# Gated cross-attention with a coupled feed-forward on one core: context and input of the next batch transposed in slot 7, queries projected in slot 0 and keys in slot 1

## The chip, the core and the metric

The kernel runs on one core of a Trainium2 chip. The core has five engines that run side by side and meet at semaphores: TensorE (PE; matmuls and transposes), VectorE (DVE), ScalarE (ACT), GpSimd (POOL) and SyncE (SP, which here only issues DMA transfers). Each engine takes its instructions in program order; an instruction that waits for a semaphore holds back all that stand behind it on that engine. The metric is the device time of one execution in microseconds (us); lower is better.

## The reference

Eight batches of 256 rows and 256 columns. All is float32.

```python
def xattn(query, key, value, Wq, bq, Wk, bk, Wv, bv, Wo, bo):     # 16 heads of 16
    q, k, v = proj(query, Wq, bq), proj(key, Wk, bk), proj(value, Wv, bv)
    scores = jnp.einsum('bhqd,bhkd->bhqk', q, k) / jnp.sqrt(jnp.float32(D_K))
    p_attn = jax.nn.softmax(scores, axis=-1)
    x = jnp.einsum('bhqk,bhkd->bhqd', p_attn, v)
    return x.transpose(0, 2, 1, 3).reshape(B, S, HEADS * D_K) @ Wo.T + bo

x = x + jnp.tanh(g_xattn[0]) * xattn(_layernorm(x), ctx, ctx, ...)
x = x + jnp.tanh(g_ffn[0]) * ffn(_layernorm(x), ...)   # 3 cycles: a 4-layer net gives a coupling per row,
                                                       # out = out + coupling * twist(out)
```

## The kernel before, in words

The attention is a pipeline over the eight batches. `run_steps` makes steps 1 to 9; in step s five batches stand in five stages, named a to e: a = s is projected (queries, keys), b = s - 1 has its scores computed once to find each row's maximum, c = s - 2 has them computed again, transposed, for the exponential and the product with the values, d = s - 3 is normalised and goes through the output projection, e = s - 4 is transposed as the state of the feed-forward. Batches 0 and 1 are projected ahead of the steps. After step 9 comes the feed-forward of all batches, which the change doesn't touch.

A step has eight slots, j = 0 to 7. In each slot TensorE does the `scores` of one pair of head groups for b (line 581, "max product") and for c (line 589, "exp product"), interleaved, and then `times_values` (line 641) of the slot before. What a stage needs beside that is written by hand into certain slots, in the `step` function of every engine. VectorE's part of a slot is `max_of` (line 1197, two reductions), ScalarE's two exponentials (line 1020). The two score banks of each kind are freed by these, so TensorE can be about one slot ahead.

The scores work on stacks: `q_st` and `k_st` hold for each head the rows of the high and the low part of queries and keys (and the maxima), so that one matmul gives the sum of the products. Queries and keys come out of TensorE into PSUM; ScalarE writes the high part (`split_q`, `split_k`, line 930), VectorE the rest (`low_q`, `low_k`, line 1243), and SP copies them within SBUF into the stack of the batch: twelve copies of 128 KB per batch (line 308: four of q_hi, two of q_lo, four of k_hi, two of k_lo). There are three stacks in turn (ring). Slot 0 waits for all twelve of batch b:

```python
                if b and j == 0:
                    pe.wait_ge(stacked[b.ring], b.count_of_ring(STACKED))
                if c and j % 4 == 0:
                    pe.wait_ge(max_stored[j // 4], c.count(MAX_STORED, MAX_STORED))
```

The second wait is for the maxima of c: `split_max` on VectorE, a transpose on TensorE (`transpose_max`), a copy on ScalarE (`copy_max`) and two small transfers by SP (`store_max`, line 339) put them into the stack, the first half of the heads (max0) during the step in which the batch is b, the second half (max1) at the start of the next.

To be projected, batch a needs its context (`c_in`) and its normalised input (`xn`) transposed: `transpose_context` and `transpose_x` on TensorE, `copy_context` and `copy_x_t` on ScalarE, `split_context` on VectorE for the low part of the context. In this kernel they stand in slots 0 and 1 of step a, the query projection in slot 2, the key projection in slot 3. `xn` is made in the step before: statistics on VectorE (`input_statistics`, slot 2), scale and normalisation on GpSimd. Input and context are loaded by SP (`load`) two steps ahead.

Three PSUM banks (`misc`) serve all these side tasks in turn. `USES` lists for each bank the order of its users, and `free_bank` makes TensorE wait until the user before has been read.

Of the kernel before, what the change touches and what calls it, by code (L numbers as in the profile page):

```python
# [27 lines left out]
C = D // P  # L28
# [16 lines left out]
STAGES = "ABCDE"  # L45
# [29 lines left out]
class Step:  # L75
# [3 lines left out]
    def batch(self, stage):  # L79

        lag = STAGES.index(stage)
        if not 0 <= self.base - lag < B:
            return None
        return At(self.base - lag)
# [8 lines left out]
def build(nc, x, ctx_in, g_xattn, g_ffn, wq, bq, wk, bk, wv, bv, wo, bo,  # L93
          w1, b1, w2, b2, w3, b3, w4, b4, gw1, gb1, gw2, gb2, gw3, gb3, arange, out):
    with ExitStack() as stack:
# [3 lines left out]
        def sem(name):  # L99
# [153 lines left out]
            [("o_a", "D", o_normed, 2, 1), ("o_b", "D", o_normed, 2, 2), ("o_nt", "D", o_nt_copied, 1, 1), ("y", "D", x2_done, 1, 1)],  # L253
            [("c_t", "A", ct_lo_done, 1, 1), ("k", "A", k_lo_done, 2, 2), ("v", "B", v_done, 1, 1)],
            [("max1", "C", max_t_copied, 2, 2), ("x_t", "A", x_t_copied, 1, 1), ("q", "A", q_lo_done, 2, 2),
             ("max0", "B", max_t_copied, 2, 1), ("x2_t", "E", state_ready, 2, 2)],
# [37 lines left out]
        def _(sp):  # L294
# [74 lines left out]
            def step(st):  # L369
# [158 lines left out]
        def _(pe):  # L528
# [137 lines left out]
            def products(p, k):  # L666
# [5 lines left out]
                if n == 0:  # L672
                    pe.wait_ge(w1_split, 8)
                    pe.wait_ge(max_t_copied, 2 * (B - 2) + 2)
# [63 lines left out]
            def output_bias():  # L738

                pe.wait_ge(bv_repeated, C)  # L740
                pe.wait_ge(w_t_copied, 4)
                product(misc[0][:, 0:D], [(x2n[:, ci, 0:P], wqo[:, 1, ci, :]) for ci in range(C)]
# [41 lines left out]
            def step(st):  # L784
                a, b, c, d, e = (st.batch(x) for x in STAGES)
                a = a if st.base >= 2 else None
                for j in range(8):
# [49 lines left out]
            transpose_x(Step(0), At(0))  # L837
            transpose_context(Step(0), At(0))
# [4 lines left out]
            transpose_x(Step(1), At(1))  # L843
            transpose_weight(2, weight_bank[2])
            transpose_weight(3, weight_bank[3])
            transpose_context(Step(1), At(1))
# [53 lines left out]
        def _(act):  # L900
# [109 lines left out]
            def step(st):  # L1010
                a, b, c, d, e = (st.batch(x) for x in STAGES)
                a = a if st.base >= 2 else None
                for j in range(8):
# [8 lines left out]
                    if j == 0:  # L1022
                        if d:
                            copy_outputs(d, 1)
                        if a:
                            copy_context(a)
                        if c:
                            copy_max(c, 1, "max1")
                    if j == 1:
                        if a:  # L1030
                            copy_x_t(a)
                        if st.base == LAST:
                            copy_state(e, misc[bank_of("x2_t")])
                    if j == 2 and a:
                        split_q(a)
                    if j == 3:
                        if d:
                            copy_normed(d)
                        if a:
# [418 lines left out]
```

## Time and profile before

| | us |
|---|---|
| median of 3 runs | 339.33 (333.78 to 339.42) |
| the profiled execution's own time | 339.76 |
| its span in the profile | 337.6 |
| TensorE busy | 266.9 (79% of the span) |
| VectorE busy | 193.5 (57%) |
| ScalarE busy | 171.1 (51%) |
| GpSimd busy | 110.4 (33%) |
| mean granted TensorE clock | 0.87 of full speed |

How to read it: steps 1 to 9 take the stretch from 30.67 to about 258 us; the rest is the feed-forward. A granted clock of 1.00 is TensorE's level of 2.4 GHz, 0.50 that of 1.2 GHz. A line of a timeline names the start, the duration, the engine, the line of the kernel, the operation, what is written from what, and in brackets the idle time of the engine before it with what ended it. "SPq" is SP's own queue: the time in which SP issues a transfer.

### The profile page before, as it was taken

What the parts mean: (1) busy time and instruction counts of PE and PEld (TensorE: products, weight loads), DVE (VectorE), ACT (ScalarE), POOL (GpSimd) and SP (SyncE); (2) the same over time, 40 slices, a digit from 0 to 9 for tenths busy, and PEclk for the clock granted to TensorE, in tenths of its full rate; (3) what the DMA queues carried; (4) which work ended last, traced back from release to release, by engine and by line L of the source; (5) the groups of instructions that cost most, each with busy time, mean ns of one, the idle gap of its engine ahead of it and who ended that gap; (6) DMA issues with size and microseconds to landing.
All of it is one profiled execution on the core that took longest, in us unless ns stands there. A gap on an engine that the chain in (4) does not pass through costs nothing.

```text
span 337.6 us, 5571 instructions
## 1 busy us (share of the span) xinstructions
PE 266.9 (79%) x1916; PEld 179.5 (53%) x1916; DVE 193.5 (57%) x477; ACT 171.1 (51%) x364; POOL 110.4 (33%) x151
## 2 busy tenths in 40 slices
PE   2861369929967978986995995997997898999970
PEld 1651256616745755754663673674655585566530
DVE  6451757944874864773773674746112032988746
ACT  2340005615644654663564564647566644566683
POOL 7100430910331332323314005006509159990000
PEclk9995557976997995996997898999897997999995
DMA  7199971891590690591193095000000000000015
GB/s 188 62 135 160 124 168 64 104 88 38 98 121 4 130 122 4 116 122 16 34 123 38 2 132 59 4 4 1 2 2 0 2 0 0 0 3 0 3 62 187
DMA packets 24571, 21.28 MB, mean 63 GB/s; under 512 B 3776, under 2 KB 24512, under 8 KB 24544
## 3 DMA queue, kind: packets, MB, share of 16 engines
q1 hardware_dynamic: 23440, 20.26, 39.5%
q10 hardware_dynamic: 576, 0.52, 0.6%
q8 instruction: 16, 0.26, 0.4%
q0 software_dynamic: 528, 0.14, 0.3%
q14 instruction: 11, 0.09, 0.1%
HBM read 5.97 MB, written 2.10 MB: 24 GB/s over the span
## 4 chain that ended last, share of the span: by engine, by line
PE 50%; DMA 17%; SPq 17%; DVE 6%; ACT 5%; issue 4%; DVEq 1%; POOL 0%; ACTq 0%
SPq L308 14%; DMA k_st<-k_lo 14%; PE bank L684 8%; PE bank L713 7%; PE bank L551 7%; PE bank L581 6%; PE bank L641 6%; PE bank L545 5%; PE bank L704 3%; PE bank L662 3%; SPq L339 3%; PE bank L589 2%; DMA q_st<-max_t 2%; PE bank L722 2%; DVE neg_max L1197 1%
## 5 line engine op out<-in xcount | busy, mean ns | idle before, releaser
L1197 DVE TENSOR_REDUCE neg_max<-bank 128x2 f32<-128x512 f32 x128 | 82.3, 685 | 63.9 <-PE bank L581 63.9
L1020 ACT ACTIVATE probs<-bank 128x512 f32<-128x512 f32 x128 | 69.6, 599 | 48.6 <-PE bank L589 48.6
L581 PE MATMUL bank<-k_st,q_st 48*128 48x256 f32 x256 | 53.8, 355 | 43.1 <-DMA k_st<-k_lo 33.4
L581 PEld LDWEIGHTS bank<-k_st,q_st 48*128 48x128 f32 x256 | 39.0, 225 | 60.0 <-DMA k_st<-k_lo 36.5
L589 PE MATMUL bank<-q_st,k_st 50*128 50x256 f32 x256 | 51.1, 335 | 2.1 <-ACT probs L1020 2.1
L641 PE MATMUL bank<-probs,v_sl 128*32 128x256 f32 x512 | 45.8, 433 | 0.6 <-ACT probs L1020 0.6
L589 PEld LDWEIGHTS bank<-q_st,k_st 50*128 50x128 f32 x256 | 36.9, 210 | 5.6 <-issue 3.0
L441 POOL TENSOR_TENSOR var_eps<-mean_var_all,eps 128x2 f32<-128x2 f32 x8 | 1.6, 195 | 97.0 <-DVE mean_var_all L1238 97.0
L441 POOL TENSOR_TENSOR var_eps<-mean_var,eps 128x2 f32<-128x2 f32 x8 | 1.6, 195 | 88.7 <-DVE mean_var L1221 88.7
L713 PE MATMUL bank<-v_sl,w_sb 128*128 128x512 f32 x48 | 23.7, 616 | 1.8 <-ACT v_sl L938 1.2
L487 POOL TENSOR_SCALAR xr<-x,mean_var_all,rstd_all 128x256 f32<-128x256 f32 x16 | 21.5, 1352 | 0.0
L551 PE MATMUL bank<-x_t,wqo 128*128 128x256 f32 x64 | 17.5, 421 | 0.0
L478 POOL TENSOR_SCALAR x2n<-x,mean_var_all,rstd_all 128x256 f32<-128x256 f32 x14 | 17.0, 1225 | 0.7
L1227 DVE SCALAR_TENSOR_TENSOR x<-bank,tanh_g,x_b 128x512 f32<-128x512 f32 x8 | 5.9, 743 | 19.1 <-PE bank L551 19.1
L492 POOL TENSOR_SCALAR tw<-xr 128x128 f32<-128x128 f32 x32 | 16.6, 541 | 0.7
L641 PEld LDWEIGHTS bank<-probs,v_sl 128*32 128x32 f32 x512 | 10.6, 113 | 10.5 <-issue 2.5
L1250 DVE RECIPROCAL rden<-bank 128x16 f32<-128x16 f32 x16 | 4.1, 253 | 21.0 <-PE bank L662 21.0
L938 ACT ACTIVATE v_sl<-bank,b_sb 128x512 f32<-128x512 f32 x24 | 15.2, 685 | 0.8 <-PE bank L704 0.7
L551 PE MATMUL bank<-wqo,o_nt 128*128 128x256 f32 x64 | 15.2, 381 | 0.0
L945 ACT ACTIVATE probs<-bank,b_sb 128x512 f32<-128x512 f32 x12 | 8.2, 687 | 13.5 <-PE bank L713 13.5
L551 PEld LDWEIGHTS bank<-x_t,wqo 128*128 128x128 f32 x64 | 12.6, 207 | 4.4 <-issue 2.8
L987 ACT CAST max_t<-bank 32x128 fp32r<-32x128 f32 x16 | 4.0, 253 | 21.4 <-PE bank L652 21.3
(184 smaller groups left out, 529.0 us busy)
## 6 DMA issues: line engine op xcount, KB each, us to landing
q_st<-q_hi SPq DMA_DIRECT2D x32, 128.0 KB, 4.2
k_st<-k_hi SPq DMA_DIRECT2D x32, 128.0 KB, 6.6
x_in<-in_x_dram SPq DMA_DIRECT2D x8, 256.0 KB, 2.9
c_in<-in_ctx_dram SPq DMA_DIRECT2D x8, 256.0 KB, 3.5
q_st<-q_lo SPq DMA_DIRECT2D x16, 128.0 KB, 5.5
k_st<-k_lo SPq DMA_DIRECT2D x16, 128.0 KB, 6.6
out_dram<-x SPq DMA_DIRECT2D x8, 256.0 KB, 2.2
q_st<-max_t SPq DMA_DIRECT2D x32, 8.0 KB
```

The source lines that it names most:

```text
L308: sp.dma_start(stack[at.ring][first:first + DK, :, :].bitcast(FP32), part[:, at.u, c, :].bitcast(FP32)).then_inc(stacked[at.ring], 16)
L478: last = nc.gpsimd.tensor_scalar(x2n[:, t, :], x2[:, d.n(), t, :], mean_all[:, d.n(), t:t + 1], rstd_all[:, d.n(), t:t + 1], ALU.subtract, ...
L487: last = nc.gpsimd.tensor_scalar(xr[:, b, t, :], x2[:, b, t, :], mean_all[:, b, t:t + 1], rstd_all[:, b, t:t + 1], ALU.subtract, ALU.mult)
L545: last = nc.tensor.transpose(psum[:, c * S + t * P:c * S + (t + 1) * P], src[:, t, c * P:(c + 1) * P], ident[:, :])
L551: last = nc.tensor.matmul(psum, lhs_t, rhs, start=(i == 0), stop=(i == len(pairs) - 1))
L581: return nc.tensor.matmul(s1_bank[i][:, t * S:(t + 1) * S], q_st[b.ring][rows, j, t * P:(t + 1) * P], k_st[b.ring][rows, j, :], start=True ...
L589: return nc.tensor.matmul(st_bank[e][:, i * S:(i + 1) * S], k_st[c.ring][rows, 2 * g + i, t * P:(t + 1) * P], q_st[c.ring][rows, 2 * g + i ...
L641: last = nc.tensor.matmul(pv_bank[SLOT * i:SLOT * (i + 1), g % 2 * S:(g % 2 + 1) * S], v_sl[:, c.u, t, 4 * g + i, :], probs[:, j % 2, 2 * ...
L684: last = nc.tensor.matmul(uv_psum(n)[:, :], x_part[p % 2][ci][:, k // TC, k % TC * P:(k % TC + 1) * P], w_part[:, ci, :], start=(i == 0), ...
L713: last = nc.tensor.matmul(l2_bank[:, :], w2_sb[:, ci, :], h1[n % 2][:, ci, :], start=(ci == 0), stop=(ci == C - 1))
L1020: nc.scalar.activation(probs[:, j % 2, 2 * e_row:2 * e_row + 2, :].rearrange("p i s -> p (i s)"), st_bank[e_row][:, :], ACT.Exp, scale=DK ...
L1197: nc.vector.tensor_reduce(neg_max[:, j // 4, i, j % 4, :], s1_bank[i][:, :].rearrange("p (t s) -> p t s", t=TC), AX.X, ALU.max, negate=Tru ...
```

## The change

Stage N is added ahead of A: in step s it is batch s + 1. Context and input of that batch are transposed at the end of slot 7 of the step before, and copied by ScalarE there; queries are projected in slot 0 and keys in slot 1 of step a. Also moved: o_a, o_b (the outputs' transposes) go to slots 1 and 2, the state's transposes from slot 6 to slot 5, both halves of the value projection to slot 5, and `input_statistics` from slot 2 to slot 3. On SP, `load` moves behind the stack copies and the first half of the maxima behind `load`. The order of the users of the three banks follows. The core of the diff (what follows it in the other engines is told in words above):

```diff
-STAGES = "ABCDE"
+STAGES = "NABCDE"
...
 # SP
                 if a:
+                    stack_queries(a)
+                    stack_keys_hi(a)
+                    stack_keys_lo(a)
                     if a.base + 2 < B:
                         load(At(a.base + 2))
-                    stack_queries(a)
-                    stack_keys_hi(a)
                 if b:
                     store_max(b, 0)
-                if a:
-                    stack_keys_lo(a)
...
 # TensorE
                     if j == 0:
+                        if c:
+                            if c.base == 1:
+                                pe.wait_ge(wo_bv_added, 1)
+                            transpose_max(st, c, 1, "max1")
                         if a:
-                            transpose_context(st, a)
+                            project_q(st, a)
+                    if j == 1:
                         if d:
-                            if d.base == 0:
-                                pe.wait_ge(wo_bv_added, 1)
                             transpose_outputs(st, d, 0)
-                        if c:
-                            transpose_max(st, c, 1, "max1")
-                    if j == 1:
                         if a:
-                            transpose_x(st, a)
-                        if d:
-                            transpose_outputs(st, d, 1)
+                            project_k(st, a)
...
-                    if j == 2 and a:
-                        project_q(st, a)
-                    if j == 3:
-                        if d:
-                            transpose_normed(st, d)
-                        if a:
-                            project_k(st, a)
+                    if j == 2 and d:
+                        transpose_outputs(st, d, 1)
+                    if j == 3 and d:
+                        transpose_normed(st, d)
...
-                    if j == 5 and b:
-                        project_v(st, b, 0)
-                    if j == 6:
-                        if e and st.base < LAST:
+                    if j == 5:
+                        if e and st.base < B:
                             transpose_state(st, e)
                         if b:
-                            project_v(st, b, 1)
+                            for t in range(TC):
+                                project_v(st, b, t)
+                    if j == 6 and st.base == B:
+                        transpose_state(st, e)
+                    if j == 7 and n:
+                        transpose_context(st, n)
+                        transpose_x(st, n)
```

SP's queue around step 4 (batch 4 goes into ring 1, q_st_50 and k_st_53; q_st_51 is that of batch 2, q_st_49 that of batch 3). Before:

```order
L339 DMA q_st_51<-max_t 2x8x128 x2
L297 DMA x_in<-in_x_dram 128x2x256
L301 DMA c_in<-in_ctx_dram 128x2x256
L308 DMA q_st_50<-q_hi 16x8x256 x4
L308 DMA q_st_50<-q_lo 16x8x256 x2
L308 DMA k_st_53<-k_hi 16x8x256 x4
L339 DMA q_st_49<-max_t 2x8x128 x2
L308 DMA k_st_53<-k_lo 16x8x256 x2
```

and with the change (its lines are numbered one higher):

```order
L340 DMA q_st_51<-max_t 2x8x128 x4
L309 DMA q_st_50<-q_hi 16x8x256 x4
L309 DMA q_st_50<-q_lo 16x8x256 x2
L309 DMA k_st_53<-k_hi 16x8x256 x4
L309 DMA k_st_53<-k_lo 16x8x256 x2
L298 DMA x_in<-in_x_dram 128x2x256
L302 DMA c_in<-in_ctx_dram 128x2x256
L340 DMA q_st_49<-max_t 2x8x128 x4
```

The two loads moved from ahead of the stack copies to behind them, and the max0 transfer of batch 3 (two of the last row's four; the other two are its max1 in the next step) from between the keys to the end.

VectorE in slots 1 to 4 of step 4 (neg_max is `max_of`, ct_lo `split_context`, rden and o_n `norm_outputs`, stats and mean_var `input_statistics`, max_parts `split_max`). Before:

```order
L1197 TENSOR_REDUCE neg_max<-bank 128x2 x2
L1250 RECIPROCAL rden<-bank 128x16
L1254 TENSOR_TENSOR o_n<-bank,rden 128x2x128
L1216 BN_STATS stats<-x_in 128x6 x2
L1221 BN_AGGR mean_var<-stats 128x2 x2
L1197 TENSOR_REDUCE neg_max<-bank 128x2 x2
L1243 SCALAR_TENSOR_TENSOR q_lo<-bank,bqk,q_hi 128x256 x2
L1208 CAST max_parts<-neg_max 128x2x8
L1210 TENSOR_TENSOR max_parts<-neg_max,max_parts 128x2x8
L1197 TENSOR_REDUCE neg_max<-bank 128x2 x2
L1243 SCALAR_TENSOR_TENSOR k_lo<-bank,bqk,k_hi 128x256 x2
```

and with the change:

```order
L1243 SCALAR_TENSOR_TENSOR q_lo<-bank,bqk,q_hi 128x256 x2
L1250 RECIPROCAL rden<-bank 128x16
L1254 TENSOR_TENSOR o_n<-bank,rden 128x2x128
L1197 TENSOR_REDUCE neg_max<-bank 128x2 x2
L1250 RECIPROCAL rden<-bank 128x16
L1254 TENSOR_TENSOR o_n<-bank,rden 128x2x128
L1243 SCALAR_TENSOR_TENSOR k_lo<-bank,bqk,k_hi 128x256 x2
L1197 TENSOR_REDUCE neg_max<-bank 128x2 x2
L1216 BN_STATS stats<-x_in 128x6 x2
L1221 BN_AGGR mean_var<-stats 128x2 x2
L1208 CAST max_parts<-neg_max 128x2x8
L1210 TENSOR_TENSOR max_parts<-neg_max,max_parts 128x2x8
```

low_q and low_k now stand in slots 1 and 2 beside both norms, and the statistics directly ahead of the max_parts of max0.

ScalarE from slot 7 of step 3 to slot 1 of step 4 (probs are the exponentials, o_t the outputs, max_t `copy_max`), with the change:

```order
L1020 ACTIVATE probs<-bank 128x512 x2
L971 CAST ct_hi<-bank 128x512
L975 COPY x_t<-bank 128x512
L1020 ACTIVATE probs<-bank 128x512 x2
L991 COPY o_t<-bank 128x512
L987 CAST max_t<-bank 32x128
L930 ACTIVATE q_hi<-bank,bqk 128x256 x2
```

Before, ct_hi stood between o_t and max_t, x_t in slot 1 and q_hi in slot 2. The high part of the queries is now the last of slot 0.

## Rows read from the trace of the kernel before

**Rows 1.** The page's chain that ended last, by engine and line, shares of the span

```profile
SPq L308 14%; DMA k_st<-k_lo 14%; PE bank L684 8%; PE bank L713 7%; PE bank L551 7%; PE bank L581 6%; PE bank L641 6%; PE bank L545 5%; PE bank L704 3%; PE bank L662 3%; SPq L339 3%; PE bank L589 2%; DMA q_st<-max_t 2%; PE bank L722 2%; DVE neg_max L1197 1%
```

**Rows 2.** Waits between 76 and 209 us: who waited for whom, us, times, longest

```profile
PE bank L581 <- DMA k_st<-k_lo: 25.2, 6, 6.1
```

**Rows 3.** Timeline of TensorE, start us, us: first score matmul of steps 2, 3, 4, 8

```profile
49.92 0.55 PE L581 MATMUL bank<-k_st,q_st 48*128 48x256 f32 x1 [2.66 <-DMA q_st<-max_t]
...
76.07 0.58 PE L581 MATMUL bank<-k_st,q_st 48*128 48x256 f32 x1 [6.07 <-DMA k_st<-k_lo]
...
102.98 0.54 PE L581 MATMUL bank<-k_st,q_st 48*128 48x256 f32 x1 [4.24 <-DMA k_st<-k_lo]
...
208.47 0.38 PE L581 MATMUL bank<-k_st,q_st 48*128 48x256 f32 x1 [3.64 <-DMA k_st<-k_lo]
```

**Rows 4.** Timeline of TensorE in step 4: first scores of slots 1 to 7, last values

```profile
106.88 0.38 PE L581 MATMUL bank<-k_st,q_st 48*128 48x256 f32 x1
...
109.16 0.38 PE L581 MATMUL bank<-k_st,q_st 48*128 48x256 f32 x1
...
112.33 0.38 PE L581 MATMUL bank<-k_st,q_st 48*128 48x256 f32 x1
...
115.58 0.38 PE L581 MATMUL bank<-k_st,q_st 48*128 48x256 f32 x1
...
118.77 0.38 PE L581 MATMUL bank<-k_st,q_st 48*128 48x256 f32 x1
...
120.91 0.38 PE L581 MATMUL bank<-k_st,q_st 48*128 48x256 f32 x1
...
123.44 0.39 PE L581 MATMUL bank<-k_st,q_st 48*128 48x256 f32 x1
...
124.12 0.64 PE L641 MATMUL bank<-probs,v_sl 128*32 128x256 f32 x8
```

**Rows 5.** Chain of waits in step 4: start us, us, what

```profile
110.48 1.94 PE bank L551 x8
...
113.36 0.60 SPq L308
...
122.41 5.79 DMA k_st<-k_lo
```

**Rows 6.** Chain of waits in step 2

```profile
59.58 0.60 SPq L308
...
68.11 7.92 DMA k_st<-k_lo
```

**Rows 7.** Windows: PE, PEld, DVE, ACT, POOL busy (x), then PEclk, DMA share, GB/s

```profile
115.00:126.00 11.00, 9.76 (x95) 6.61 (x93) 8.39 (x19) 6.88 (x17) 3.43 (x6) 1.00 1.10 136
...
127.00:128.00 1.00, 0.00 (x0) 0.00 (x0) 0.00 (x0) 0.00 (x0) 1.00 (x3) 0.50 0.01 2
128.20:133.20 5.00, 4.96 (x31) 3.52 (x33) 1.97 (x4) 2.51 (x5) 0.33 (x1) 0.50 0.00 0
...
135.40:137.20 1.80, 1.80 (x19) 1.20 (x20) 1.38 (x3) 1.23 (x3) 0.00 (x0) 1.00 0.85 277
```

**Rows 8.** Timeline of VectorE and GpSimd in step 4, slots 2 to 4

```profile
110.91 0.25 DVE L1250 RECIPROCAL rden<-bank 128x16 f32<-128x16 f32 x1
...
112.34 0.25 DVE L1221 BATCH_NORM_AGGREGATE mean_var<-stats 128x2 f32<-128x6 f32 x2
112.87 1.29 DVE L1197 TENSOR_REDUCE neg_max<-bank 128x2 f32<-128x512 f32 x2 [0.28 <-PE bank L581]
...
113.83 2.43 POOL L456 TENSOR_SCALAR xn<-x_in,mean_var,rstd 128x256 f32<-128x256 f32 x2
...
114.08 0.87 DVE L1243 SCALAR_TENSOR_TENSOR q_lo<-bank,bqk,q_hi 128x256 fp32r<-128x256 f32 x2
...
115.16 0.45 DVE L1210 TENSOR_TENSOR max_parts<-neg_max,max_parts 128x16 fp32r<-128x16 f32 x1
```

More of the change, by code:

```diff
@@ L79, in batch @@
     def batch(self, stage):
-        lag = STAGES.index(stage)
+        lag = STAGES.index(stage) - 1
         if not 0 <= self.base - lag < B:
@@ L252, in build @@
         USES = [
[L253 to L256, printed above, removed]
+            [("max1", "C", max_t_copied, 2, 2), ("o_a", "D", o_normed, 2, 1), ("o_b", "D", o_normed, 2, 2),
+             ("o_nt", "D", o_nt_copied, 1, 1), ("y", "D", x2_done, 1, 1)],
+            [("k", "A", k_lo_done, 2, 2), ("v", "B", v_done, 1, 1), ("c_t", "N", ct_lo_done, 1, 1)],
+            [("q", "A", q_lo_done, 2, 2), ("max0", "B", max_t_copied, 2, 1), ("x2_t", "E", state_ready, 2, 2),
+             ("x_t", "N", x_t_copied, 1, 1)],
         ]
@@ L741, in output_bias @@
                 pe.wait_ge(w_t_copied, 4)
+                pe.wait_ge(max_t_copied, 2)
                 product(misc[0][:, 0:D], [(x2n[:, ci, 0:P], wqo[:, 1, ci, :]) for ci in range(C)]
@@ L784, in step @@
             def step(st):
-                a, b, c, d, e = (st.batch(x) for x in STAGES)
+                n, a, b, c, d, e = (st.batch(x) for x in STAGES)
                 a = a if st.base >= 2 else None
@@ L836, in _ @@
             transpose_weight(1, weight_bank[1])
-            transpose_x(Step(0), At(0))
-            transpose_context(Step(0), At(0))
+            transpose_x(Step(-1), At(0))
+            transpose_context(Step(-1), At(0))
             pe.wait_ge(w_t_copied, 2)
@@ L842, in _ @@
             project_k(Step(0), At(0))
-            transpose_x(Step(1), At(1))
+            transpose_x(Step(0), At(1))
             transpose_weight(2, weight_bank[2])
             transpose_weight(3, weight_bank[3])
-            transpose_context(Step(1), At(1))
+            transpose_context(Step(0), At(1))
             project_q(Step(1), At(1))
@@ L1010, in step @@
             def step(st):
-                a, b, c, d, e = (st.batch(x) for x in STAGES)
+                n, a, b, c, d, e = (st.batch(x) for x in STAGES)
                 a = a if st.base >= 2 else None
@@ L1024, in step @@
                             copy_outputs(d, 1)
-                        if a:
-                            copy_context(a)
                         if c:
                             copy_max(c, 1, "max1")
+                        if a:
+                            split_q(a)
                     if j == 1:
                         if a:
-                            copy_x_t(a)
+                            split_k(a)
                         if st.base == LAST:
                             copy_state(e, misc[bank_of("x2_t")])
[L1034 to L1039, printed above, removed]
-                            split_k(a)
+                    if j == 3 and d:
+                        copy_normed(d)
                     if j == 4:
@@ L1045, in step @@
                             copy_max(b, 0, "max0")
+                    if j == 5 and e and st.base < B:
+                        copy_state(e, misc[bank_of("x2_t")])
                     if j == 6 and b:
                         copy_values(b)
-                    if j == 7 and e and st.base < LAST:
+                    if j == 7 and n:
+                        copy_context(n)
+                        copy_x_t(n)
+                    if j == 7 and st.base == B:
                         copy_state(e, misc[bank_of("x2_t")])
@@ L1282, in step @@
             def step(st):
-                a, b, c, d, e = (st.batch(x) for x in STAGES)
+                n, a, b, c, d, e = (st.batch(x) for x in STAGES)
                 a = a if st.base >= 2 else None
@@ L1291, in step @@
                         max_of(b, j)
-                    if j == 0 and d:
-                        norm_outputs(d, 0)
-                    if j == 1 and a:
+                    if j == 0 and a:
                         split_context(a)
+                    if j == 1:
+                        if a:
+                            low_q(a)
+                        if d:
+                            norm_outputs(d, 0)
                     if j == 2:
@@ L1298, in step @@
                             norm_outputs(d, 1)
-                        if st.base + 1 < B:
-                            input_statistics(At(st.base + 1))
-                    if j == 3 and a:
-                        low_q(a)
-                    if j == 4 and a:
-                        low_k(a)
+                        if a:
+                            low_k(a)
+                    if j == 3 and n:
+                        input_statistics(n)
                     if j == 5 and d:
```

2 lines of the change are left out of this document (1 added, 1 removed).

## The prediction

> **What bounds the kernel now.** I read the chain that ended last first. Beside TensorE's own lines it holds two that are no arithmetic: the issues of the stack copies on SP, 14% of the span, and the landing of the last of them, k_lo, another 14% [rows 1]. The waits say where this bites: in the stretch from 76 to 209 us TensorE stood six times before the first score matmul of a step (line 581), until k_lo had landed, 25.2 us in all [rows 2]. The starts of the steps give their length: step 2 begins at 49.92, step 3 at 76.07, step 4 at 102.98, step 8 at 208.47 [rows 3], so 26.4 us for each of the six from 2 to 7 (158.55 / 6).
>
> The chain inside step 4 shows why k_lo is late. The query projection stands in slot 2 and ends at 112.4; ScalarE evicts q_hi; SP issues the first copy at 113.36; the last copy is issued at 122.41 and lands 5.79 later, at 128.20 [rows 5]. So the stack needs 14.84 us from its first issue, and the first issue comes 10.38 us after the step's start. It is the data that fills these 14.84 us: between 115 and 126 the DMA engines are at full share with 136 GB/s [rows 7], and 12 copies of 128 KB are 1.57 MB, 11.6 us at that rate; some 1.6 us pass before the data flows and some 2 after it. TensorE meanwhile finishes slot 7 at 124.76 [rows 4] and idles 3.4 us.
>
> The idle time costs a second time. The granted clock is 0.50 from 127 on and stays so in 128.2 to 133.2, when the engine is busy again, whereas it is 1.00 in 115 to 126 [rows 7]. A slot 0 that starts in this state is dear: in step 4 it takes 3.90 us (102.98 to 106.88), and slot 1 with about as much work takes 2.28 [rows 3, 4].
>
> **The change part by part.** No arithmetic is added or removed. Every count of matmuls, copies and transfers stays; they move.
>
> *The queries two slots earlier.* I count from T0, the first score matmul of a step, at full clock. A slot without extras is 1.32 (slot 7, 123.44 to 124.76); slot 2 with the query projection 3.17; slot 3 with four transposes and the key projection 3.25; slot 4 with the transposed maxima and project_y 3.19; slot 5 with half of the values 2.14; slot 6, which has the state's transposes beside the other half, 2.53, so four transposes are 0.39 and half the values 0.82 [rows 4]. The new slot 0 holds scores, values, one small transpose and the query projection: 3.3. In the present step q_hi was issued 113.36 - 112.42 = 0.94 after its projection [rows 5], so the first copy goes out at T0 + 4.3 instead of T0 + 10.4. Queries and keys now follow one another on SP without the two maxima between; the DMA engines are the limit either way, so I keep 14.9: k_lo lands at T0 + 19.2.
>
> *The loads behind the stacks.* Input and context of two batches on (512 KB) now stand on SP's queue after the stack copies and before the first half of the maxima, max0, which the next step's slot 0 waits for. These loads run at 277 GB/s in 135.4 to 137.2 [rows 7], 1.8 us. If they hold max0 up, it lands at T0 + 19.2 + 1.8 = T0 + 21.0 in steps 2 to 5; steps 6 and 7 have no loads. The Trainium skill (DMA: Bandwidth & Descriptors, section Queues, rings and completion order) says that each DMA engine takes a ring's descriptors in order and that a completion count lands only after that engine's earlier writes; by that rule the small max0 transfer pays the loads in full, the 21.0. No run yet shows a load between a stack and max0.
>
> *TensorE's own step.* New slots: 3.3; 3.25; 1.32 + 0.39 = 1.7 for slots 2 and 3; 3.2; 1.32 + 0.39 + 1.64 = 3.35; slot 6 empty, 1.5 with the two maxima (1.29 [rows 8]) that pace it; 1.32 + 0.78 + 0.1 = 2.2. Sum 20.2.
>
> *VectorE in slots 1 to 4.* It gets more work per short slot, in program order. From the rows of step 4: two maxima 1.29; low_q 0.87 and low_k the same; one norm_outputs with the statistics 1.68 (110.91 to 112.59), of which the norm is 0.7; low_q plus split_max 1.45 (114.16 to 115.61), so split_max about 0.7 [rows 8]. Slot 1's maxima start at T0 + 3.8 and end at 5.1; low_q to 6.0; norm to 6.7. Slot 2 begins at 6.55, its maxima end at 8.4, the second norm waits for its transposes and ends at 9.2; low_k to 10.1. Slot 3's maxima therefore end at 11.4 and not at 10.3; the statistics, moved here, to 12.4; split_max to 13.1. TensorE reaches the transpose of max0 in slot 4 at about 12 and waits a microsecond for it, after most of another at the slot's start. Slot 5 begins at 15.1 instead of 13.2. I add 1.9: **22.2 us** a step. Below, the cost is nothing if VectorE keeps up (then the DMA bound of 21.0 decides); above, I take 1.4 more, another late norm and low_k.
>
> The transposes of the next batch in slot 7 need its xn. GpSimd takes 3.7 from the statistics to the end of xn (112.59 to 116.26 [rows 8]); T0 + 12.4 + 3.7 = 16.1, and slot 7 asks for it at about 21. Hidden with 5 us to spare. The copies of ct_hi and x_t reach into the next slot 0 by under 1 us, beside 1.3 us of scores and values: hidden.
>
> *The clock.* With 22.2 of work against 21.0 of DMA no idle time is left between steps, so I expect 1.00 there, from step 4 on.
>
> **The sum**, against this execution's 339.76 (span 337.6). Step 2 still starts at 49.92, behind the weight loads, at the lower level. Its slot 0 holds scores, 0.68 (123.44 to 124.12 [rows 4]), the small transpose, 0.1, and 1.94 of projection [rows 5], 2.72 in all, times 1.71 (3.90 / 2.28): 4.7. So its first copy goes at 55.6 instead of 59.58. Its k_lo needed 68.11 + 7.92 - 59.58 = 16.45 from the first issue [rows 6]: landed at 72.1, max0 at 73.9, the start of step 3. Step 2 has little other work, so TensorE idles some 3 us before and step 3 probably starts low once more: slot 0 costs 3.3 × 0.71 = 2.3 more. Step 3 ends at 73.9 + 22.2 + 2.3 - 0.4 (no state to transpose yet) = 98.0. Steps 4, 5, 6: 3 × 22.2, 164.6. Step 7 has no next batch, 0.8 of transposes and some of the statistics less: 21.0, so step 8 starts at 185.6 instead of 208.47. That is 22.9. Step 8's first slot no longer starts low: an estimate of 0.6 less. 339.76 - 23.5 = 316.3; the median of the runs shown is 339.33, 0.4 lower, so 316. What follows step 8 doesn't change.
>
> **The rivals.**
> *A: VectorE keeps up and step 3 starts at full clock.* The slots of the present kernel show hardly a wait of TensorE for the maxima, which speaks for it; the bunching in slots 1 to 4 against it. A step is then 21.0 (DMA): 5 × 1.2 and 2.3 less, 308.
> *B: max0 behind the loads becomes the bound.* If the loads move no faster than the stacks (136 GB/s, 3.9 us), max0 lands at T0 + 23.1: 2.1 more in step 2 and 0.9 in each of 3 to 5, and with a wait after each step the lower level may return in one or two of them, 2.3 each: 321 (2.1 + 2.7) to 326. Against it stands the 277 GB/s. This is the case in which the rule of the skill named above counts most.
> *C: nothing gained.* The stack still decides, because the copies start earlier but land as late. That would need 6 us more for the same 1.57 MB; the DMA engines show no traffic in the first 5 us of a step (0 GB/s in 128.2 to 133.2 [rows 7]), so there is room. 335 to 340.
> *D: slower.* The transposes of x in slot 7 wait for xn, which passes VectorE's slot 3 and GpSimd. It decides once xn is later than my count by the 5 us to spare and the 3.9 gained per step, 9 us in all; at 10 us late a step is 27.3, six steps 164 instead of 158.6: 345. The wait for xn at its present place in slot 1 doesn't show it, and GpSimd is idle most of that time.
>
> **How the numbers follow.** My forecast, a step of 21.6 to 23.2, has 0.53 (its own range 313 to 322); A 0.2; B 0.18; C 0.05; D 0.04. 316 is the forecast's. The range goes from A's 308 to B's upper end, 326. Two per cent, 6.8 us, is about what a measurement of this kernel can tell from no change; the forecast, A and B are beyond it: faster 0.91, same 0.05, slower 0.04.
>
> **What would show it.** First issue of the stack 4.3 after T0, k_lo landed near T0 + 19; no wait of line 581 for k_lo from step 4 on; clock 1.00 across the starts of steps 5 to 8; steps of 22.2, with a pause of TensorE before the transpose of max0 in slot 4 ended by max_parts. Wrong if line 581 waits for max_t at slot 0 (B), if slot 7 waits for xn (D), or if the steps are 21 (A).

## The result and the profile after

The changed kernel takes 307.08 us (median of 4 runs, 303.21 to 309.43) against 338.53 (333.78 to 339.42) of the kernel before: a ratio of 0.907 [0.878, 0.937]. The profiled execution took 308.02, its span is 305.9. On another chip the same kernel took 307.39 (6 runs) against 337.87 (11 runs), ratio 0.911 [0.906, 0.916]; the profile of an execution there (304.61, span 302.5) is called the second profile below. Ratios and intervals are taken over the runs within 1.5% of the fastest of their kernel, medians over all runs.

The page of the kernel after: engines, granted clock in 40 slices, the chain by line.

```profile
span 305.9 us, 5570 instructions
...
PE 255.9 (84%) x1916; PEld 171.5 (56%) x1916; DVE 189.3 (62%) x477; ACT 170.8 (56%) x364; POOL 111.7 (37%) x151
...
PEclk9995556999999999999999999998979989999995
...
PE bank L551 17%; PE bank L684 8%; PE bank L581 8%; DVE neg_max L1197 8%; PE bank L713 7%; PE bank L641 7%; PE bank L545 5%; PE bank L704 3%; PE bank L589 3%; PE bank L662 3%; DMA k_st<-k_lo 3%; SPq L309 2%; PE bank L722 2%; DVE stats L1216 1%; PE bank L652 1%
```

The 28% of the chain that lay in issuing and landing the stack [rows 1] are down to 5%, those of one stack ahead of step 1 (issued from 15.12 on, landed at 30.30). From the eighth slice to the 27th, from 53.5 us to the end of step 8, the clock stays at 9 or more. The waits of TensorE, columns as in [rows 2], between 71 and 179 us:

```profile
PE bank L581 <- issue: 3.4, 7, 1.2
...
PEld bank L652 <- DVE max_parts L1210: 3.2, 5, 0.7
```

The 25.2 us of waiting for k_lo [rows 2] are gone. What is left at the first scores of a step is small, and the second line is new: the transpose of max0 waits for VectorE. The starts of steps 2, 3, 4 and 8, timeline of TensorE (beside [rows 3]):

```profile
50.26 0.58 PE L581 MATMUL bank<-k_st,q_st 48*128 48x256 f32 x1
...
71.80 0.35 PE L581 MATMUL bank<-k_st,q_st 48*128 48x256 f32 x1 [1.16 <-issue]
...
93.23 0.35 PE L581 MATMUL bank<-k_st,q_st 48*128 48x256 f32 x1 [0.22 <-issue]
...
178.48 0.35 PE L581 MATMUL bank<-k_st,q_st 48*128 48x256 f32 x1 [0.36 <-ACT probs L1020]
```

Step 8 starts 30.0 us earlier. Steps 5, 6 and 7 start at 114.78, 136.33 and 157.87, so a step takes 21.5 where it took 26.4. One step (step 5: starts of slots 0, 3 and 4, the transpose of max0 in slot 4, starts of slots 5 and 7, start of step 6):

```profile
114.78 0.38 PE L581 MATMUL bank<-k_st,q_st 48*128 48x256 f32 x1
...
123.05 0.38 PE L581 MATMUL bank<-k_st,q_st 48*128 48x256 f32 x1
...
125.36 0.35 PE L581 MATMUL bank<-k_st,q_st 48*128 48x256 f32 x1 [0.41 <-issue]
...
127.20 0.28 PE L652 MATMUL bank<-ident,max_parts 128*32 128x128 f32 x1 [0.22 <-DVE max_parts L1210]
...
129.19 0.38 PE L581 MATMUL bank<-k_st,q_st 48*128 48x256 f32 x1
...
133.74 0.35 PE L581 MATMUL bank<-k_st,q_st 48*128 48x256 f32 x1
...
136.33 0.38 PE L581 MATMUL bank<-k_st,q_st 48*128 48x256 f32 x1
```

VectorE in the same stretch is what TensorE waits for in slots 3 and 4. From the maxima of slot 2 to split_max it has no idle time:

```profile
121.76 1.29 DVE L1197 TENSOR_REDUCE neg_max<-bank 128x2 f32<-128x512 f32 x2 [0.56 <-PE bank L581]
123.16 0.26 DVE L1250 RECIPROCAL rden<-bank 128x16 f32<-128x16 f32 x1
123.45 0.42 DVE L1254 TENSOR_TENSOR o_n<-bank,rden 128x256 f32<-128x256 f32 x1
123.79 0.86 DVE L1243 SCALAR_TENSOR_TENSOR k_lo<-bank,bqk,k_hi 128x256 fp32r<-128x256 f32 x2
124.58 1.27 DVE L1197 TENSOR_REDUCE neg_max<-bank 128x2 f32<-128x512 f32 x2
125.77 0.74 DVE L1216 BATCH_NORM_STATS2 stats<-x_in 128x6 f32<-128x256 f32 x2
126.59 0.25 DVE L1221 BATCH_NORM_AGGREGATE mean_var<-stats 128x2 f32<-128x6 f32 x2
126.75 0.14 DVE L1208 CAST max_parts<-neg_max 128x16 fp32r<-128x16 f32 x1
126.97 0.18 DVE L1210 TENSOR_TENSOR max_parts<-neg_max,max_parts 128x16 fp32r<-128x16 f32 x1
```

SP in step 5 (start and time of the issues), and the median from issue to landing of k_lo in 114 to 137:

```profile
118.99 2.52 SPq L309 DMA_DIRECT2D q_st<-q_hi  x4
...
125.43 1.25 SPq L309 DMA_DIRECT2D k_st<-k_lo  x2
...
k_st<-k_lo SPq DMA_DIRECT2D x2, 128.0 KB, 7.6
```

The first copy goes out 4.21 after the step's start (118.99 - 114.78); the second k_lo is issued at about 126.07 and lands at about 133.7, 18.9 after the start and 2.6 before the next step. Windows of the kernel after, columns as in [rows 7]: what follows the pause ahead of step 3, and all that stands behind step 8's start:

```profile
71.80:76.00 4.20, 4.20 (x41) 2.84 (x41) 2.89 (x5) 2.61 (x7) 1.27 (x2) 1.00 0.01 2
...
178.48:306.00 127.52, 108.82 (x667) 69.37 (x667) 64.85 (x195) 76.88 (x162) 53.99 (x67) 0.93 0.05 18
```

### The profile page after: what moved, and what is told of

It is laid out like the page before. It is cut to its first block, busy times and chain, and to the rows that moved or that the text cites. A ratio compares the mean times of both kernels' runs of the same rounds, so it can differ in the third digit from the quotient of the medians.

```text
span 305.9 us, 5570 instructions
## 1 busy us (share of the span) xinstructions
PE 255.9 (84%) x1916; PEld 171.5 (56%) x1916; DVE 189.3 (62%) x477; ACT 170.8 (56%) x364; POOL 111.7 (37%) x151
## 4 chain that ended last, share of the span: by engine, by line
PE 66%; DVE 17%; ACT 4%; DMA 4%; issue 3%; DVEq 3%; SPq 2%; POOL 0%; ACTq 0%
PE bank L551 17%; PE bank L684 8%; PE bank L581 8%; DVE neg_max L1197 8%; PE bank L713 7%; PE bank L641 7%; PE bank L545 5%; PE bank L704 3%; PE bank L589 3%; PE bank L662 3%; DMA k_st<-k_lo 3%; SPq L309 2%; PE bank L722 2%; DVE stats L1216 1%; PE bank L652 1%
## 5 line engine op out<-in xcount | busy, mean ns | idle before, releaser
L1020 ACT ACTIVATE probs<-bank 128x512 f32<-128x512 f32 x128 | 70.7, 604 | 28.2 <-PE bank L589 28.0
L581 PE MATMUL bank<-k_st,q_st 48*128 48x256 f32 x256 | 51.9, 334 | 22.1 <-DVE neg_max L1197 8.5
L581 PEld LDWEIGHTS bank<-k_st,q_st 48*128 48x128 f32 x256 | 35.5, 202 | 42.0 <-DVE neg_max L1197 18.6
L589 PE MATMUL bank<-q_st,k_st 50*128 50x256 f32 x256 | 50.0, 318 | 2.1 <-ACT probs L1020 2.1
L641 PE MATMUL bank<-probs,v_sl 128*32 128x256 f32 x512 | 41.5, 396 | 0.6 <-ACT probs L1020 0.6
L589 PEld LDWEIGHTS bank<-q_st,k_st 50*128 50x128 f32 x256 | 33.7, 189 | 5.6 <-issue 3.0
L487 POOL TENSOR_SCALAR xr<-x,mean_var_all,rstd_all 128x256 f32<-128x256 f32 x16 | 21.5, 1349 | 0.0
L478 POOL TENSOR_SCALAR x2n<-x,mean_var_all,rstd_all 128x256 f32<-128x256 f32 x14 | 18.1, 1299 | 0.7
L641 PEld LDWEIGHTS bank<-probs,v_sl 128*32 128x32 f32 x512 | 10.1, 108 | 9.6 <-ACT probs L1020 1.1
L456 POOL TENSOR_SCALAR xn<-x_in,mean_var,rstd 128x256 f32<-128x256 f32 x12 | 14.6, 1221 | 0.6
L987 ACT CAST max_t<-bank 32x128 fp32r<-32x128 f32 x16 | 4.1, 257 | 18.3 <-PE bank L652 18.1
L713 PEld LDWEIGHTS bank<-v_sl,w_sb 128*128 128x128 f32 x48 | 8.1, 189 | 10.8 <-issue 6.7
```

Of the source, the lines that this page charges most:

```text
L478: last = nc.gpsimd.tensor_scalar(x2n[:, t, :], x2[:, d.n(), t, :], mean_all[:, d.n(), t:t + 1], rstd_all[:, d.n(), t:t + 1], ALU.subtract, ...
L487: last = nc.gpsimd.tensor_scalar(xr[:, b, t, :], x2[:, b, t, :], mean_all[:, b, t:t + 1], rstd_all[:, b, t:t + 1], ALU.subtract, ALU.mult)
L581: return nc.tensor.matmul(s1_bank[i][:, t * S:(t + 1) * S], q_st[b.ring][rows, j, t * P:(t + 1) * P], k_st[b.ring][rows, j, :], start=True ...
L589: return nc.tensor.matmul(st_bank[e][:, i * S:(i + 1) * S], k_st[c.ring][rows, 2 * g + i, t * P:(t + 1) * P], q_st[c.ring][rows, 2 * g + i ...
L641: last = nc.tensor.matmul(pv_bank[SLOT * i:SLOT * (i + 1), g % 2 * S:(g % 2 + 1) * S], v_sl[:, c.u, t, 4 * g + i, :], probs[:, j % 2, 2 * ...
L713: last = nc.tensor.matmul(l2_bank[:, :], w2_sb[:, ci, :], h1[n % 2][:, ci, :], start=(ci == 0), stop=(ci == C - 1))
```

## The experiments

All ratios are against the kernel before, on the same chip.

**The clock alone.** Kernel before, with filler products on TensorE after slot 7, so that it doesn't idle while it waits for k_lo.

```diff
+                if 2 <= st.base < B:
+                    if d:
+                        pe.wait_ge(x2_done, d.count(1, 1))
+                    for _ in range(5 if st.base == 2 else 3):
+                        nc.tensor.matmul(misc[0][:, :], ident[:, :], wqo..., start=True, stop=True)
```

> The kernel before with filler: behind slot 7 of steps 2 to 7 TensorE does 5 (step 2) or 3 (steps 3 to 7) extra 128x512 products into a bank that nobody reads, about 1 us each, in the time in which it otherwise waits for k_lo. Output unchanged. Theory (the idle time costs a second time, through the granted clock): the clock stays 1.00 over the step starts, slots 0 and 1 of steps 3 to 8 take 2.3 each instead of up to 4.28 and 3.3, together some 13 us less: 326 us; what is left of the wait for k_lo hardly changes, as the whole step moves. Rival (the lower clock costs nothing, slots 0 and 1 are paced by VectorE and ScalarE): 338 to 340.

Measured: 324.62 us, ratio 0.967 [0.961, 0.973]. Start of steps 3 and 4, and the window up to the start of step 8:

```profile
76.00 0.38 PE L581 MATMUL bank<-k_st,q_st 48*128 48x256 f32 x1 [1.83 <-DMA k_st<-k_lo]
...
99.91 0.38 PE L581 MATMUL bank<-k_st,q_st 48*128 48x256 f32 x1 [1.33 <-DMA k_st<-k_lo]
...
71.00:195.22 124.22, 117.72 (x1006) 76.56 (x1005) 85.06 (x194) 70.24 (x156) 38.15 (x48) 1.00 0.60 82
```

k_lo still ends the wait before each of steps 3 to 8, but the granted clock is 1.00 throughout and the step has gone from 26.4 to 23.5 to 24.0, because queries and keys are projected sooner in a fast slot 0. So the lower level alone cost 3.3% of 336.7, 11 us, more than a third of the change's gain. It is no longer paid either once TensorE stops waiting.

**SP's order alone.** Kernel before, with the changed order on SP and nothing else.

```diff
-                    if a.base + 2 < B:
-                        load(At(a.base + 2))
                     stack_queries(a)
                     stack_keys_hi(a)
+                    stack_keys_lo(a)
+                    if a.base + 2 < B:
+                        load(At(a.base + 2))
                 if b:
                     store_max(b, 0)
-                if a:
-                    stack_keys_lo(a)
```

> The kernel before with SP's order alone as in the change: stack copies, then the loads of input and context, then max0. Queries and keys stay in slots 2 and 3. Theory (max0 pays for the loads ahead of it in the queue): slot 0 of steps 3 to 6 waits for max0 instead of k_lo, 1.5 to 1.8 us later: about 6 us more, 345. Rival (a small transfer isn't held by the loads, and k_lo issued 1.4 us earlier lands earlier): 330 to 338.

Measured: 343.93 us, ratio 1.025 [1.017, 1.032]. The start of step 4, and the chain that ends there (start, us, what):

```profile
105.07 0.55 PE L580 MATMUL bank<-k_st,q_st 48*128 48x256 f32 x1 [5.69 <-DMA q_st<-max_t]
...
88.36 0.59 SPq L308
...
96.51 0.61 SPq L297
...
98.41 6.56 DMA q_st<-max_t
```

In this step the first copy is issued at 88.36; max0 lands at 104.97, 16.61 after it, where the stack alone needed 14.84 [rows 5]; in this very step the last k_lo, issued at 95.85, landed 7.3 later, at about 103.15. The two 256 KB loads ahead of the small transfer cost it 1.8 us, the price in the prediction. The rule of the Trainium skill named there (DMA: Bandwidth & Descriptors, section Queues, rings and completion order) agrees with this: the second load, issued at 97.16, landed 7.7 later, at about 104.8, and the 8 KB behind it at 104.97. The order on SP is thus a loss of 7 us by itself; it gained nothing in the change.

**SP's order put back.** The changed kernel with the order on SP as it was before (the diff above the other way round).

> The changed kernel with SP's order alone put back: loads ahead of the stack copies, max0 between the two keys. Theory (the projections in slots 0 and 1 are the gain; the order on SP is worth little, since VectorE and TensorE set the step at 21.5 and the stack still lands before): 305 to 310, the same as the changed kernel's 307. Rival (SP's order is a needed half: k_lo stands behind a max0 that isn't there before slot 4, and lands after slot 7): waits for k_lo of 1 to 3 us per step come back with the lower clock, 315 to 330.

Measured: 306.86 us, ratio 0.914 [0.907, 0.921]: the same as the change, steps 4 to 6 of 21.55. With the stack issued 6 us earlier, neither order is on the path of steps 4 to 7. Loads ahead of the stack cost nothing here, and in the change loads ahead of max0 cost no more than the pause of 1.16 us before step 3.

**A shorter stack.** Eight copies instead of twelve, in the kernel before and in the changed one. These kernels leave out the second pair of copies of k_hi and both copies of k_lo, so their scores lack those products; TensorE's work is the same.

```diff
-        STACKED = 16 * 6 * C
+        STACKED = 16 * 4 * C
...
-                stack_part(at, k_st, 1, k_hi)
...
-                stack_part(at, k_st, 2, k_lo)
```

> The kernel before with 8 stack copies per batch instead of 12: the second copy of k_hi and both of k_lo are left out, so the scores lack those products; all else stays. Theory (the data of the copies sets the end of a step): 1.05 MB need some 11 us from the first issue at T0 + 10.4, so the stack lands at T0 + 21.4, about when TensorE is through; the wait and the low clock both go: steps of 21 to 21.8, 305 to 311 us in all, about as with the change. Rival (another wait stands right behind it, so that the copies are not what the step is worth): above 320.

> The changed kernel with 8 stack copies per batch instead of 12 (the second of k_hi and both of k_lo are left out, so the scores lack those products). Theory (the transfers are hidden in the changed kernel, apart from the end of step 2): steps 3 to 7 stay at 21.55, step 2 ends 1.2 us earlier: 305 to 307. Rival (the copies still pace the steps, by a wait that the profile puts on another engine): 300 or below.

Measured: in the kernel before 298.0 us, ratio 0.881 [0.871, 0.891], steps of 19.99 to 20.57 from step 3 on and no wait for the stack from step 4 on. That is lower than expected, in part because the shorter stacks ahead of the steps let step 1 start at 26.42 instead of 30.67. In the changed kernel 303.8, ratio 0.896 [0.890, 0.902], with steps 4 to 6 still of 21.56 (starts 88.43, 109.99, 131.55): its gain lies ahead of step 1, which starts at 25.11 instead of 30.34 after shorter stacks. So the stack bounded the kernel before and doesn't bound a step of the changed one from step 4 on. The first run shows one thing more: the old distribution over the slots would itself need a microsecond less per step than the new one, if it had not to wait. The new order pays that for its early stack, and the next runs ask on which engine.

**VectorE.** In the changed kernel, first the statistics alone moved from slot 3 to slot 4, then also low_k from slot 2 to slot 3.

```diff
                             norm_outputs(d, 1)
-                        if a:
-                            low_k(a)
-                    if j == 3 and n:
+                    if j == 3 and a:
+                        low_k(a)
+                    if j == 4 and n:
                         input_statistics(n)
```

> The changed kernel with input_statistics moved from slot 3 to slot 4 of VectorE, behind the maxima there; nothing else. Output unchanged. Theory (the 1.0 us by which a step of the changed kernel, 21.55, is longer than the 20.55 of the kernel before with short stacks, is VectorE's bunching in slots 1 to 4): split_max is ready 1 us earlier, slot 4 falls from 3.83 to about 3.2, slot 3 stays at 2.31; steps of 20.9 to 21.0: 303. Rival (slot 4 is long because of ScalarE's late exponentials or the bank, not because of split_max): 307.

> The changed kernel with low_k moved from slot 2 to slot 3 and input_statistics from slot 3 to slot 4 of VectorE, each behind the maxima of its slot. Output unchanged. Theory: slots 3 and 4 fall to 1.8 and 3.2, so TensorE alone would make steps of 20.4; but max0 behind the loads lands at about T0 + 20.9 in steps 2 to 5, so these end at 20.9 with a wait for max_t in slot 0, and only steps 6 and 7 at 20.4: 302 to 303. Rival (the loads don't hold max0 up by that much, the transfers have slack): 20.4 in all steps, 300 or below.

Measured: the statistics alone 307.22 us, ratio 0.905 [0.900, 0.911], against the expectation. Its slot 4 takes 3.50 instead of 3.83 and its steps 20.9 to 21.2, as meant: steps 3 to 7 together took 105.17 instead of 106.68. But in the profiled execution slot 0 of step 2 took 4.64 instead of 3.19, at a clock of 0.53, and step 3 started at 72.72 instead of 71.80; that ate much of the gain. With low_k moved too 305.58, ratio 0.902 [0.896, 0.908], 3 more than expected: starts of steps 3 to 6, and the window around the first of them:

```profile
71.11 0.35 PE L581 MATMUL bank<-k_st,q_st 48*128 48x256 f32 x1 [1.98 <-issue]
...
94.25 0.35 PE L581 MATMUL bank<-k_st,q_st 48*128 48x256 f32 x1 [1.32 <-issue]
...
115.19 0.35 PE L581 MATMUL bank<-k_st,q_st 48*128 48x256 f32 x1 [0.25 <-issue]
...
136.20 0.35 PE L581 MATMUL bank<-k_st,q_st 48*128 48x256 f32 x1 [0.34 <-issue]
...
70.00:75.00 5.00, 3.89 (x22) 2.52 (x23) 2.71 (x6) 1.82 (x4) 3.13 (x6) 0.66 0.03 2
```

Slots 2, 3 and 4 now take 1.82, 1.82 and 3.36: VectorE keeps up. But the steps end at 20.94 and 21.01 with a short pause behind each of them, though TensorE has less to do. That is the T0 + 21.0 that the prediction gave for max0 behind the loads. The profile names no releaser there, so the next run takes the suspected one away.

**VectorE, and max0 ahead of the loads.** The kernel of the run before, with `store_max(b, 0)` between the stack and `load`.

```diff
                     stack_keys_lo(a)
-                    if a.base + 2 < B:
-                        load(At(a.base + 2))
                 if b:
                     store_max(b, 0)
+                if a and a.base + 2 < B:
+                    load(At(a.base + 2))
```

> As a_dve, and on SP the transfer of max0 ahead of the two loads instead of behind them. Output unchanged. Theory: now nothing but the stack, landed at T0 + 19.2, and max0 right behind it are on the queue; steps of 20.4, and step 2 ends 1.2 earlier, as its end waited for max0: 299 to 300, 2 to 3 us below a_dve. Rival (max0 wasn't held): the same as a_dve.

Measured: 300.47 us, ratio 0.887 [0.882, 0.893]. Starts of steps 4, 5 and 6:

```profile
91.85 0.38 PE L581 MATMUL bank<-k_st,q_st 48*128 48x256 f32 x1
...
112.45 0.38 PE L581 MATMUL bank<-k_st,q_st 48*128 48x256 f32 x1
...
133.05 0.38 PE L581 MATMUL bank<-k_st,q_st 48*128 48x256 f32 x1
```

Steps of 20.60 with no pause between them, and step 3 (71.22) starts after 0.28 us instead of the 1.98 us pause and at a clock of 1.00. This shows that the pauses of the run before came from max0 standing behind the loads. The last load need not have landed for it: in step 4 of that run the second load, issued at 108.08, landed 7.3 later, at about 115.4, and step 5 had begun at 115.19. Run again beside the changed kernel on one chip:

> The changed kernel as it is, beside a_dve_sp on the same chip: 304 to 309.

> The kernel of a_dve_sp again, beside the changed kernel on the same chip. Theory (VectorE's order and max0 behind the loads are worth 1 us in each of five steps): 5 to 6 us below a_again, 300 to 302. Rival (the difference between the two so far is that of two chips): within 2 us of a_again.

Measured: 301.42 (6 runs), ratio 0.895 [0.891, 0.899], and 307.39 for the changed kernel, ratio 0.911 [0.906, 0.916]: 6.0 us better, the fastest version with the full computation, and faster than both kernels.

**One slot later.** The changed kernel with the queries in slot 1 and the keys in slot 2, on TensorE, ScalarE and VectorE.

```diff
                     if j == 0:
...
-                        if a:
-                            project_q(st, a)
                     if j == 1:
...
                         if a:
-                            project_k(st, a)
+                            project_q(st, a)
...
-                    if j == 2 and d:
-                        transpose_outputs(st, d, 1)
+                    if j == 2:
+                        if d:
+                            transpose_outputs(st, d, 1)
+                        if a:
+                            project_k(st, a)
```

> The changed kernel with the query projection in slot 1 and the key projection in slot 2, with their evictions and low parts one slot later on ScalarE and VectorE; the transposes of the next batch stay in slot 7 and SP's order stays. Output unchanged. Theory (the end of a step is the first issue of the stack + 14.9 + 1.8 for the loads, as soon as that is later than the engines are through): first issue at T0 + 6.0 instead of T0 + 4.2, max0 at T0 + 22.7; steps 3 to 5 of 22.5 to 22.7, steps 6 and 7, without loads, 21 to 21.6; in all 4 to 6 us more than the changed kernel: 311 to 313. Rival (a slot more or less doesn't matter once the transposes are out of the way): 307.

Measured: 319.95 us, ratio 0.951 [0.945, 0.956], 8 more than expected. Start of step 4 and its first 6 us:

```profile
98.01 0.35 PE L581 MATMUL bank<-k_st,q_st 48*128 48x256 f32 x1 [2.03 <-issue]
...
98.00:104.00 6.00, 5.99 (x42) 3.90 (x43) 3.76 (x7) 2.66 (x6) 1.56 (x3) 0.72 0.01 3
```

In step 5, at full clock, the first copy goes out 6.19 after the start, and 6.19 + 14.9 + 1.8 = 22.89; the step took 22.94. In step 4 the slots 0 and 1 ran partly at the lower level, the first copy went out only at 7.76, and 7.76 + 16.7 = 24.46; the step took 24.36. So the wait (here one of max0 behind the loads) and the clock add up: the pause ahead of step 4 was followed by the lower level, the slow projection delayed the stack, and the step took 1.4 us more than step 5. The expectation had the sum of the wait but not that. A loop that keeps itself going isn't shown: the pause behind the slow step 4 was 1.21, the one behind step 5, at full clock, 1.36. Nor is step 4 all of the 8 us: step 2 took 26.07, where it took 21.54 in the changed kernel (23.47 in its second profile), and the stretch behind step 8's start 129.6 instead of 127.4 (124.4). It is the wait of the prediction's case B, but not for B's reason: the sums above come out with 1.8 for the loads and not B's 3.9, and the stack is 2 us later.

## Why the prediction was right or wrong

The forecast was 316 us, the range 308 to 326; the measured 307.08 lies 0.9 below its low end. Direction and mechanism were right; the sum was 8.3 us too high against the profiled 308.02, and 11.7 against the second profile. Where these stand, start by start (each rounded):

| term | predicted | measured | second profile |
|---|---|---|---|
| start of step 3 | 73.9 | 71.80 | 70.94 |
| step 3 | 24.1 | 21.43 | 21.86 |
| steps 4 to 6 | 3 × 22.2 | 64.64 | 64.66 |
| step 7 | 21.0 | 20.61 | 20.61 |
| from step 8 on | 130.7 | 129.5 | 126.5 |

**The first issue at T0 + 4.3: right** (4.21). **k_lo at T0 + 19.2: right** (about 18.9), and with it that the wait of line 581 goes and the clock stays at 1.00.

**max0 behind the loads, T0 + 21.0: right as a price**, hidden in the change itself, whose step of 21.55 is longer. It is seen bare in the kernel with SP's order alone (16.61 against 14.84) and in the kernel with VectorE relieved (steps of 20.94 and 21.01, which became 20.60 once max0 went first).

**TensorE's own step of 20.2: 0.4 low.** The kernel with neither wait takes 20.60. The largest single difference is slot 7 with the eight transposes, 2.59 (133.74 to 136.33 in the changed kernel) against 2.2.

**VectorE's 1.9: the step that failed in size.** The order of events was right: VectorE is behind by slot 3, and TensorE waits in slots 3 and 4. But each piece is a little shorter when VectorE runs without idle time: the second norm ended 9.1 after T0 and not 9.2, low_k 9.9 and not 10.1, the statistics 12.1 and not 12.4, and split_max took 0.4 instead of 0.7 and ended at 12.4 and not 13.1. Slot 5 began 14.41 after T0 instead of 15.1; behind it 7.14 were left, as predicted (22.2 - 15.1). That is the whole difference between 22.2 and 21.55 (the prediction's own terms, 20.2 and 1.9, add to 22.1). Against the 20.60 of the kernel with neither wait, VectorE's part was 0.95 and not 1.9; TensorE's 0.4 in the other direction hid part of that error, which was luck.

**The low slot 0 of step 3: the step that failed by itself.** The prediction let TensorE idle some 3 us before step 3 and then pay 2.3 for a slot 0 at the lower level. The pause was 1.16 us, because VectorE's slots stretched step 2 and TensorE was through later; in the second profile, where slot 0 of step 2 was slow too, there was none. The granted clock behind it was 1.00 in both, so nothing of the 2.3 was paid for the clock. Step 3 was 2.7 and 2.2 shorter than predicted, of which VectorE's size explains about 0.7. The term itself exists: with VectorE relieved and slot 0 of step 2 as fast as in the first profile (3.18), the pause was 1.98, the clock 0.66 in 70 to 75, and slot 0 of step 3 took 4.74. Starts of step 3 and windows of slot 0 of step 2 and of step 3's first 5 us, second profile:

```profile
70.94 0.35 PE L581 MATMUL bank<-k_st,q_st 48*128 48x256 f32 x1
...
47.47:52.85 5.38, 4.80 (x19) 3.22 (x19) 2.92 (x11) 1.99 (x5) 0.00 (x0) 0.56 0.03 8
70.94:76.00 5.06, 4.49 (x42) 2.91 (x41) 3.96 (x9) 2.88 (x7) 1.41 (x2) 1.00 0.02 3
```

**The start of step 3: another part of the miss, not the same in both profiles.** The prediction let slot 0 of step 2 run wholly at the lower level, 4.7. In the first profile the clock rose inside it (0.68 in 51 to 52, 1.00 in 52 to 55), the slot took 3.19, and the first copy went out at 54.42 instead of 55.6; from there the start of step 3 took 17.4 instead of 18.3. But that is not how the kernel always runs: in the second profile the same slot took 5.38 at a clock of 0.56, in four of the variants 4.62 to 4.65, in the one with VectorE relieved 3.18. The 4.7 was a fair size. Step 3 started early in the second profile because step 2 had already begun at 47.47 instead of 50.26.

**Step 8 and behind it: 0.6 was predicted, 1.8 came** (129.5 against 131.3), and 4.8 in the second profile. Slots 0 to 6 of step 8 gave 1.1 of it in both, slot 0 alone 1.5 (1.61 instead of 3.11). The rest, 0.6 and 3.5 from slot 7 of step 8 to the end, differs from one execution to the next, and no term of the change explains it: the granted clock from step 8's start on was 0.91 in the kernel before, 0.93 in the first profile and 0.95 in the second.

**The range.** Its low end was case A's 308, whose two parts (steps at the floor of 21.0, step 3 at full clock) were right to think of. What happened in the first profile was half of the one, all of the other, and an earlier end of step 2 that no case held. Had the low end allowed for the latter, it would have been 306 (308 - 2.1). The four runs of the first measurement lie between 303.21 and 309.43, so that the median came 0.9 below the range and not inside it is within what one execution differs from the next; that the forecast itself was some 8 us too high is not.

**The rivals.** A came nearest, though by another sum. B didn't occur in a step of the changed kernel from step 4 on; its wait, at a price of 1.8 and not 3.9, did in two neighbours, the old order with SP's part alone and the queries one slot later. C fell with the first issue and the landing. D did not occur: in step 5 the statistics end at 126.84, xn at 130.53, and slot 7 asks for it only at 135.80, 21.0 after T0 as predicted; its rows on GpSimd and TensorE:

```profile
128.10 2.43 POOL L456 TENSOR_SCALAR xn<-x_in,mean_var,rstd 128x256 f32<-128x256 f32 x2
...
135.80 0.60 PE L545 MATMUL bank<-ident,xn 128*128 128x128 f32 x4
```

It stays open why the clock rises early in slot 0 of step 2 in one execution and late in another (3.19 and 5.38 in two executions of the changed kernel). The profile names no releaser for the pause before step 3. The second load, ahead of max0 on the queue, was issued at 62.84 and landed 8.9 later, at about 71.7, and step 3 began at 71.80; that points to max0, as in the variant with VectorE relieved, where moving it showed it. The other moves of the change (the outputs' and the state's transposes, both halves of the values in slot 5) were not run by themselves.

```profile
62.84 0.49 SPq L302 DMA_DIRECT2D c_in<-in_ctx_dram  x1
...
c_in<-in_ctx_dram SPq DMA_DIRECT2D x1, 256.0 KB, 8.9
```

## What to carry to other kernels

Price a recurring wait with the clock that it costs behind it: here 25 us of waiting cost another 11, and where the work slowed behind a pause is what the next wait hangs on, the step gets longer by it (24.36 us instead of 22.94 with the queries one slot later). Bring the producers of a long transfer to the front of the step, put the small transfer that is waited for soonest ahead of loads with two steps to spare, and count each by what its queue carries before it. Then look again at the order on the other engines: work moved into short slots made VectorE the pace, and taking it apart and putting max0 first was worth another 6 us.

## What the runs showed of the hardware that was not expected

A pause of TensorE is not followed by the lower level every time, and its length alone doesn't tell. After 1.16 us (changed kernel, step 3), 1.32 (VectorE relieved, step 4) and 1.92 (statistics alone, step 3) the granted clock of the next 4 to 5 us was 1.00; with 1.98 (VectorE relieved, step 3) and 2.03 (one slot later, step 4) it was 0.66 and 0.72; after the 3.5 to 4.2 us of the kernel before it was 0.50 to 0.66. But it was 0.59 after another pause of 1.16 (one slot later, step 8). One pause stands at the same place in two executions of the changed kernel, ahead of the transpose of the maxima in slot 0 of step 9, 1.77 us long in both: the clock of the next 5 us was 0.66 in the first profile and 1.00 in the second. TensorE ran at 1.00 ahead of each of these. First profile (two lines), second profile, one slot later (two lines):

```profile
204.46 0.28 PE L652 MATMUL bank<-ident,max_parts 128*32 128x128 f32 x1 [1.77 <-DVE max_parts L1210]
204.46:209.46 5.00, 5.00 (x28) 3.02 (x28) 0.19 (x1) 2.16 (x5) 4.91 (x7) 0.66 0.01 3
...
204.03:209.03 5.00, 5.00 (x33) 3.46 (x33) 0.68 (x2) 2.91 (x9) 4.91 (x6) 1.00 0.01 3
...
188.01 0.35 PE L581 MATMUL bank<-k_st,q_st 48*128 48x256 f32 x1 [1.16 <-DMA q_st<-max_t]
188.01:193.01 5.00, 5.00 (x37) 2.64 (x37) 2.69 (x5) 3.93 (x8) 3.36 (x4) 0.59 0.03 7
```

Transfers that no wait in the steps shows can still cost: eight copies instead of twelve moved no step of the changed kernel from step 4 on by more than 0.1 us, and still gave some 3 us, because step 1 started earlier (25.11 us instead of 30.34 and 28.71 in the two profiles).
